# Attention scores as fp32 matmuls on 32-row groups instead of bf16 part stacks

## What was changed

The stacks, the splits and the scratch tensors in DRAM are gone. The projections keep their plain order of features, and each group of 32 rows of the two 128-row halves holds two heads (four of the last attention, whose key weights are repeated four times). ScalarE writes one version of the queries for each head of a group, with a scale and a bias that are zero on the other heads' rows. Score matmuls take 32 rows in fp32; in the second pass one matmul of 512 columns does two heads. The maxima are subtracted there by a bf16 matmul of 32 rows in all four attentions; before, the last two had them folded into the stack as two rows. VectorE's handling of the maxima has a new order, 0/1 columns (part) make the query scales, TURNS is written anew without the steps s, S and F, and the output weights of the last attention are reordered on the host.

```diff
+def head(a, i, j, v):
+    return 8 * i + 2 * j + v if ATT[a][1] == 16 else 16 * i + 4 * j + v
+def row_tiles(a):
+    versions = range(2) if ATT[a][4] == 2 * S else range(0, ATT[a][1] // 8, 2)
+    return [(qc, i, j, v) for qc in range(C) for i in range(C) for v in versions for j in range(4)]
+def pairs(a, g):
+    if ATT[a][1] == 16:
+        return [(g // 2, 2 * (g % 2) + n, 0) for n in range(2)]
+    i, jj, w = g // 4, g // 2 % 2, g % 2
+    return [(i, 2 * jj + n, 2 * w) for n in range(2)]
+def at_max(i, j, v):
+    return 16 * (v % 2) + 4 * j + 2 * i + v // 2
...
+        def rows(self, a):
+            v = ATT[a][1] // 8
+            q = self.qs[:, 0:C * v * S].rearrange("p (i v t) -> p i v t", i=C, v=v)
+            k = self.ks[:, 0:C * ATT[a][4]].rearrange("p (i t) -> p i t", i=C)
             return q, k
...
-                dq = z.scr_q.rearrange("r (d h) t -> r d (h t)", d=hd)
...
-                yield f"s{a}"
-                sp.wait_ge(z.q_parts.sem, z.q_parts.at(it, a + 1))
-                sp.dma_start(z.scr_q.rearrange("r (c p) t -> p r c t", p=P),
-                             qparts.rearrange("p (r c t) -> p r c t", r=3, c=2)).then_inc(z.scr_out.sem, 16)
-                sp.wait_ge(z.scr_out.sem, z.scr_out.at(it, 2 * a + 1))
-                at = 0
-                for part, n in SPLIT:
-                    sp.dma_start(qs[at:at + n * hd, :, :].rearrange("p h t -> p (h t)"),
-                                 dq[part].partition_broadcast(n)).then_inc(z.stk_in.sem, 16)
-                    at += n * hd
-                yield f"S{a}"
...
-                sp.wait_ge(z.k_parts.sem, z.k_parts.at(it, a + 1))
-                if kvh * hd == H:
-                    sp.dma_start(z.scr_k[a].rearrange("r (c p) t -> p r c t", p=P),
-                                 kparts[:, 0:6 * keys].rearrange("p (r c t) -> p r c t", r=3, c=2)
-                                 ).then_inc(z.scr_out.sem, 16)
...
-                sp.wait_ge(z.scr_out.sem, z.scr_out.at(it, 2 * a + 2))
...
-                for _, n in SPLIT:
-                    sp.dma_start(ks[at:at + n * hd, :, :].rearrange("p h t -> p (h t)"),
-                                 dk[0:n * hd, :]).then_inc(z.stk_in.sem, 16)
-                    at += n * hd
...
-                qs, ks = z.stacks(a)
...
-                rows = FOLD_AT if a in FOLD else NB * hd
-                full_rows = rows + 2 if a in FOLD else rows
+                qs, ks = z.rows(a)
                 nch = keys // P
                 per = h // kvh
                 ht = 512 // keys
-                for i in range(TILES[a]):
+                for i, (qc, ic, j, v) in enumerate(row_tiles(a)):
                     yield f"A{a}.{i}"
                     if i == 0:
-                        pe.wait_ge(z.stk_in.sem, z.stk_in.at(it, STACKED[a]))
-                    qc, h0 = divmod(i * ht, h)
+                        pe.wait_ge(lin_act.sem, lin_act.at(it, LIN_OUT[z.s, KEYS_IN[a]]))
                     n = T_OFF[a][z.s] + i
                     if n >= 2:
                         pe.wait_ge(sA_max.sem, sA_max.at(it, n - 1))
-                    for j in range(ht):
-                        mm = pe.matmul(psA[n % 2][:, j * keys:j * keys + keys],
-                                       qs[0:rows, h0 + j, qc * P:qc * P + P], ks[0:rows, (h0 + j) // per, :],
-                                       start=True, stop=True)
+                    for u in range(ht):
+                        mm = pe.matmul(psA[n % 2][:, u * keys:u * keys + keys],
+                                       qs[32 * j:32 * j + 32, ic, v + u, qc * P:qc * P + P],
+                                       ks[32 * j:32 * j + 32, ic, :], start=True, stop=True)
                     mm.then_inc(sA_full.sem, 1)
                 yield f"M{a}"
                 pe.wait_ge(z.nm_ok.sem, z.nm_ok.at(it, a + 1))
                 t = lin(it, z, name + "_m")[:, :].bitcast(BF)
-                for qc in range(C):
-                    mm = pe.transpose(t[:, qc * P:qc * P + P], z.mtok[:, qc * P:qc * P + P], identb[:, :])
+                for v in range(2):
+                    for qc in range(C):
+                        mm = pe.transpose(t[:, v * S + qc * P:v * S + qc * P + P],
+                                          z.mtok[:, (2 * qc + v) * P:(2 * qc + v) * P + P], identb[:, :])
                 mm.then_inc(lin_full.sem, 1)
                 tiles = [(g, s, c, pr) for g in range(h // 4) for s in range(nch // 2)
...
                 def raw(i):
                     g, s, c, pr = tiles[i]
+                    ic, j, v = pairs(a, g)[pr]
                     n = T_OFF[a][z.s] + i
                     t = psB[n % 3]
                     if mode == "add":
                         pe.wait_ge(z.sB_pre.sem, z.sB_pre.at(it, i + 1))
                     elif n >= 3:
                         pe.wait_ge(p_full.sem, p_full.at(it, n - 2))
-                    for j in range(2):
-                        hh = 4 * g + 2 * pr + j
-                        mm = pe.matmul(t[:, j * S:j * S + S], ks[0:full_rows, hh // per, c * P:c * P + P],
-                                       qs[0:full_rows, hh, :], start=(j == 0 and mode != "add"), stop=True,
-                                       skip_group_check=True)
-                    mm.then_inc(sB_raw.sem if mode == "mul" else sB_full.sem, 1)
+                    mm = pe.matmul(t[:, :], ks[32 * j:32 * j + 32, ic, c * P:c * P + P],
+                                   qs[32 * j:32 * j + 32, ic, v:v + 2, :], start=mode != "add", stop=mode == "mul",
+                                   skip_group_check=True)
+                    if mode == "mul":
+                        mm.then_inc(sB_raw.sem, 1)
+                    else:
+                        less_max(t, ic, j, v)
+                def less_max(t, ic, j, v):
+                    r = 2 * ic + v // 2
+                    pe.matmul(t[:, :], hsel[32 * j:32 * j + 32, r:r + 1].broadcast_to([32, P]),
+                              z.mT[32 * j:32 * j + 32, :], start=False, stop=True, skip_group_check=True
+                              ).then_inc(sB_full.sem, 1)
                 def finish(i):
                     g, s, c, pr = tiles[i]
+                    ic, j, v = pairs(a, g)[pr]
                     n = T_OFF[a][z.s] + i
                     t = psB[n % 3]
                     pe.wait_ge(sB_msk.sem, sB_msk.at(it, M_OFF[a][z.s] + i + 1))
                         for r in range(3):
                             pe.matmul(t[:, :], identb[:, :], mp[:, r, c:c + 1, :].broadcast_to([P, 2, S]),
                                       start=False, stop=False, skip_group_check=True)
-                    for j in range(2):
-                        hh = 4 * g + 2 * pr + j
-                        mm = pe.matmul(t[:, j * S:j * S + S], hsel[:, hh:hh + 1].broadcast_to([P, P]), z.mT[:, :],
-                                       start=False, stop=True, skip_group_check=True)
-                    mm.then_inc(sB_full.sem, 1)
+                    less_max(t, ic, j, v)
                 def product(r):
...
-                        for j in range(4):
-                            hh = 4 * g + j
-                            src = pt_tile(n, 2 * c + j // 2)[:, (j % 2) * S:(j % 2) * S + S]
-                            mm = pe.matmul(psO[32 * j:32 * j + 32, 0:S], z.value_columns(a, 2 * s + c, hh // per), src,
+                        for u in range(4):
+                            ic, j, v = pairs(a, g)[u // 2]
+                            src = pt_tile(n, 2 * c + u // 2)[:, (u % 2) * S:(u % 2) * S + S]
+                            mm = pe.matmul(psO[32 * u:32 * u + 32, 0:S],
+                                           z.value_columns(a, 2 * s + c, head(a, ic, j, v + u % 2) // per), src,
...
-            def queries(it, z, n, col, scale):
-                affine(it, z, n, c2(z.qf), lambda i: scale, lambda i: pscl[:, col + i:col + i + 1])
+            def queries(it, z, n, a):
+                t = full(it, z, n)
+                qs = z.rows(a)[0]
+                nv, sc, bi = ATT[a][1] // 8, (0, 0, 2, 4)[a], 4 * a
+                for i in range(C):
+                    for v in range(nv):
+                        ins = act.activation(qs[:, i, v, :], t[:, i * S:i * S + S], ACT.Identity,
+                                             bias=q_bias[:, bi + nv * i + v:bi + nv * i + v + 1],
+                                             scale=q_scale[:, sc + v:sc + v + 1])
...
-            def split_q(it, z, a, n):
-                dve.wait_ge(lin_act.sem, lin_act.at(it, LIN_OUT[z.s, n]))
-                qp = z.parts(a)[0].rearrange("p (r n) -> p r n", r=3)
-                split3(lambda i: link(it, i), [qp[:, r, :] for r in range(3)], z.qf, z.qf).then_inc(z.q_parts.sem, 1)
-            def split_k(it, z, a, n, rows, words):
-                dve.wait_ge(lin_act.sem, lin_act.at(it, LIN_OUT[z.s, n]))
-                kp = z.parts(a)[1][0:rows, 0:3 * words].rearrange("p (r n) -> p r n", r=3)
```

(135 more changed lines are left out.)

75 lines of the change are left out of this document (4 added, 71 removed), and 21 rows, old and new, of the table TURNS.

## What the kernel has to compute

```python
# attentions: heads, key heads, head width, keys, mask
#   self   16, 16, 16, 256   s * mask - 10000 * (1 - mask)
#   cross  16, 16, 16, 256   s * mask - 10000 * (1 - mask)
#   latent 16, 16, 16, 512   keys where the mask is 0 are left out
#   group  32,  8,  8, 256   s + mask, 4 query heads to a key head
scores = jnp.einsum('bhqd,bhkd->bhqk', q, k) * scale
probs = jax.nn.softmax(masked(scores), axis=-1)
ctx = jnp.einsum('bhqk,bhkd->bhqd', probs, v)
...
```

## Baseline

| | before |
|---|---|
| time, median of 3 | 1518.4 us (1517.87 to 1525.23) |
| span of the profiled execution | 1517.9 us |
| TensorE (PE) busy | 977.3 us, 64% |
| VectorE (DVE) busy | 859.3 us, 57% |
| ScalarE (ACT) busy | 453.8 us, 30% |
| moved by DMA | 75.94 MB, mean 50 GB/s |
| instructions | 18651 |

### Profiler output for the unedited kernel

The page is one execution under the profiler, slowest core; times in us unless marked ns, Lnnn a source line. Parts: engine busy times, 40 slices in busy tenths (PEclk is TensorE's granted clock), DMA queues, the critical chain, the costliest instruction groups (busy, mean ns, idle before and its releaser), DMA issues.

```text
span 1517.9 us, 18651 instructions
## 1 busy us (share of the span) xinstructions
PE 977.3 (64%) x5552; PEld 610.2 (40%) x5552; DVE 859.3 (57%) x2452; ACT 453.8 (30%) x838; POOL 92.2 (6%) x117
## 2 busy tenths in 40 slices
PE   3366456783786747787642854478837857577866
PEld 2134233571244523455530432345612535235655
DVE  4666446544832457777654665374447226577774
ACT  1013112630373228421120221126304722473102
POOL 3000010020001100000010000100200011000000
PEclk9579588996699859998775886788957989699987
DMA  7312121045202120000033021300442021100000
GB/s 229 88 22 72 47 70 25 1 141 114 46 16 60 55 73 2 1 1 1 0 103 93 1 90 29 94 1 1 156 101 44 15 86 66 36 2 1 0 0 14
DMA packets 45348, 75.94 MB, mean 50 GB/s; under 512 B 5456, under 2 KB 36304, under 8 KB 42616
## 3 DMA queue, kind: packets, MB, share of 16 engines
q1 hardware_dynamic: 38208, 48.85, 12.8%
q0 software_dynamic: 6464, 23.73, 4.6%
q10 hardware_dynamic: 576, 2.13, 0.4%
HBM read 60.25 MB, written 14.25 MB: 49 GB/s over the span
## 4 chain that ended last, share of the span: by engine, by line
PE 33%; DMA 28%; DVE 19%; issue 10%; ACT 5%; SPq 4%; DVEq 0%; POOL 0%; ACTq 0%; POOLq 0%
PE psL L605 6%; DMA scr_q<-stk 5%; PE psO L721 5%; PE psA L659 4%; PE psB L687 3%; DVE psA L1266 3%; PE psL L612 3%; DMA scr_k0la<-stk 3%; PE psL L768 3%; DMA scr_k1la<-stk 2%; DMA scr_k0ca<-stk 2%; DMA scr_k0sa<-stk 2%; DMA scr_k1sa<-stk 2%; DMA scr_k1ca<-stk 2%; SPq L427 2%
## 5 line engine op out<-in xcount | busy, mean ns | idle before, releaser
L1266 DVE CUSTOM_DVE_ANT_0 psA<-psA,pm 128x256 f32<-128x256 f32 (+1 forms) x512 | 239.4, 517 | 214.6 <-PE psA L659 207.4
L659 PE MATMUL psA<-stk 96*128 96x256 bf16 (+1 forms) x640 | 182.0, 372 | 272.8 <-DVE rmax L1266 68.7
L990 ACT ACTIVATE pt<-psB 128x512 f32<-128x512 f32 x320 | 186.5, 599 | 427.4 <-PE psB L705 328.0
L659 PEld LDWEIGHTS psA<-stk 96*128 96x128 bf16 x640 | 56.5, 109 | 382.0 <-issue 172.8
L687 PE MATMUL psB<-stk 98*128 98x256 bf16 (+1 forms) x768 | 155.2, 298 | 44.9 <-DMA stk<-mT 21.8
L605 PE MATMUL psL<-actT,place 128*128 128x256 f32 x448 | 122.5, 425 | 15.8 <-DVE actT L1428 5.7
L721 PE MATMUL psO<-pt,pm 128*32 128x256 f32 x1536 | 113.3, 417 | 8.1 <-ACT oh L1008 4.2
L687 PEld LDWEIGHTS psB<-stk 98*128 98x128 bf16 (+1 forms) x768 | 70.6, 105 | 105.2 <-issue 34.8
L605 PEld LDWEIGHTS psL<-actT,place 128*128 128x128 f32 x448 | 91.9, 213 | 35.9 <-issue 14.7
L1221 DVE TENSOR_TENSOR res<-psL,res 128x512 f32<-128x512 f32 x24 | 16.6, 692 | 137.2 <-PE psL L768 105.1
L523 POOL TENSOR_TENSOR rstd<-veps,mhalf 128x2 f32<-128x2 f32 x28 | 19.7, 702 | 1179.8 <-DVE veps L1207 948.5
(11 more groups left out here) (183 smaller groups left out, 1439.5 us busy)
## 6 DMA issues: line engine op xcount, KB each, us to landing
scr_q<-stk SPq DMA_DIRECT2D x16, 384.0 KB, 2.8
stk<-scr_q SPq DMA_DIRECT2D x16, 384.0 KB
stk<-scr_q SPq DMA_DIRECT2D x16, 256.0 KB
place<-in_W_w POOLq DMA_DIRECT2D x4, 1024.0 KB, 6.5
place<-in_W_m POOLq DMA_DIRECT2D x4, 1024.0 KB, 6.7
place<-in_W_w_qkv POOLq DMA_DIRECT2D x3, 768.0 KB, 4.7
stk<-scr_q SPq DMA_DIRECT2D x16, 128.0 KB
place<-in_W_w_kv POOLq DMA_DIRECT2D x3, 512.0 KB, 5.6
```

Source lines behind the costliest of these rows:

```text
L659: mm = pe.matmul(psA[n % 2][:, j * keys:j * keys + keys], qs[0:rows, h0 + j, qc * P:qc * P + P], ks[0:rows, (h0 + j) // per, :], start=Tru ...
L990: act.activation(pt_tile(r, i % 4), psB[n % 3][:, :], ACT.Exp, bias=bias).then_inc(p_full.sem, 1)
L1266: ins = dve.tensor_tensor_reduce(t, t, madd, 1.0, NEG, ALU.add, ALU.max, z.rmax[:, qc * 32 + h0 + j:qc * 32 + h0 + j + 1])
```

## A guess before measuring

The prediction took the bounce of scratch stacks through DMA as the bound: 1518 - 485 (waits) + 110 (work beneath) + 190 (TensorE) = 1333 us, between 1230 and 1460 us.

## On the chip

Slower: a run takes 23.4% more time than it did.

The kernel with the change takes 1873.2 us (median of 6 runs, 1869.53 to 1885.09) against 1519.7 us before: a ratio of 1.2336, 95% interval 1.2287 to 1.2384. It is slower by 354 us. The forecast was 1333 us.

What follows compares the result with a forecast made beforehand.

Steps and rivals of the forecast that it cites:

- the 190 us of the forecast: Added TensorE score and maxima time on the path: 190 us, above 160 us because full-height matmuls in between prevent some overlap.
- Removing the bounce: Scratch-stack writes and reads: DMA and SyncE waits of about 485 us go, an estimated 110 us of other-stream work returns.
- One behind the other: Both score passes on TensorE: 1,536 fp32 units without overlap would cost 840 us, 503 more than before.
- Neighbouring tiles in different 32-row groups overlap: Score matmuls on TensorE: if two overlap, scores cost about 420 us and TensorE gains some 160 us.
- the price of the forecast: Score matmuls on TensorE with two overlapping: 273 ns per 256 columns, from projection matmuls at 547 ns.
- The added subtractions of the maxima: Last two attentions: 256 added bf16 matmuls with the maxima cost TensorE about 80 us.
- VectorE gives up the splits: VectorE loses two subtractions and two casts, about 75 us; it stays below TensorE, so nothing more is counted.
- The way to the other side: Scores on TensorE: row groups never overlap, some 420 us reach the path, about 1563 us; chance of slower 0.11.

## Looking back

### Why the prediction was wrong

The main cause of the measured 354 us is the time that TensorE spends on the scores: 817 us in place of 307. In fp32 on 32 rows they cost 2.7 times what they cost in bf16 on the same rows (302 us of TensorE, and the kernel took 1443.8 us). On top of it TensorE got the half clock for most of the time: its mean granted clock was 0.709, and 0.966 with the same matmuls on all 128 rows, where the kernel took 1713.1 us. The experiments split the loss in steps that add up from one kernel to the next (medians):

| kernel | us | step |
|---|---|---|
| before: six-part bf16 stacks bounced through DRAM | 1519.7 | |
| no bounce and no splits, new order of turns, bf16 scores on 128 rows, no added subtractions of the maxima | 1326.8 | -192.9 |
| with the 256 added subtractions of the maxima | 1385.3 | +58.5 |
| fp32 in place of bf16 | 1713.1 | +327.8 |
| 32-row groups in place of 128 rows: the change | 1873.2 | +160.1 |

The order matters somewhat: from bf16 on 32 rows (1443.8 us) to fp32 on 32 rows is +429 us, and 32 rows in place of 128 cost 58 us in bf16. Either way fp32 is the larger part. Against the forecast of 1333 us the miss is 540 us: some 182 us of it are gain that did not come, some 356 us TensorE time on the path beyond the 190 us of the forecast.

- **Removing the bounce gives 485 us less 110 us of other work beneath it, 375 us.** Direction right, size wrong: with the bounce gone, the scores in bf16 on 128 rows and no added subtractions, the kernel gained 193 us, and that includes the splits and the new order of turns. DMA and the SyncE queue had 32% of the chain that ended last, 486 us, and they left it (446 us less), but TensorE, issue, ScalarE, VectorE and an unknown queue took 254 us of that back.
- **One behind the other, the fp32 scores would cost 840 us of TensorE.** Right in size at the full clock: with every score matmul on all 128 rows, at a granted clock of 0.966, they took 791 us.
- **Neighbouring tiles in different 32-row groups overlap and halve the scores to 420 us.** This is the step that failed: they took 817 us. They do overlap. With all scores forced into one row group they took 1299 us and the kernel 2391.6 us, so the overlap saved 37% of their time at about the same low clock, and not half. The Trainium skill, "TensorEngine Tiling (Array Packing)", section Key Properties, says that different tiles can load weights and multiply in parallel. The trace agrees: matmuls of the first and of the second pass on different row groups start at the same time, both at 702.24 us. What the forecast left out is the clock. It took 547 ns for a matmul of the projections, near what these cost with the clock at 0.966 (530 ns), and assumed that this would stay. But over 150 us in which TensorE was busy for 143.4 us with such work, the granted clock was 0.50, and with all 128 rows, busy for 109.8 of 112 us, it was 1.00. At the half clock, two matmuls side by side gained nothing over one behind the other at the full clock: one round took 2.30 us with 32 rows and 2.24 us with 128. Where the changed kernel did get the full clock, the price of the forecast came: in a stretch of 30.8 us with up to four score matmuls at once, 256 columns cost about 250 ns (an estimate, 22.45 us for 90 records of 512 columns), against 273 ns in the forecast and about 570 ns in the stretch of 150 us.
- **What set the clock.** The Trainium skill, "TensorE: Matmul & The Clock Gate", section "What's actually happening", has the clock follow how busy TensorE has been. Read as busy time alone, the trace differs, and it decides: the half clock was granted with TensorE busy for 143.4 of 150 us, and the full one with 29.2 of 30.8 us, in the same kernel. Taking the scores to 128 rows, and nothing else, brought the clock from 0.709 to 0.966. That the rows matter is shown; why the 32-row matmuls of one stretch got the full clock and those of the other did not stays open.
- **190 us of TensorE time reach the path.** Measured, 327.8 + 160.1 + 58.5 = 546.4 us: fp32, rows and subtractions.
- **The added subtractions of the maxima cost about 80 us of TensorE.** Without and with them, in bf16 on 128 rows, TensorE was busy for 991.0 and 1093.1 us, 102 us more, and the kernel took 59 us longer. In the changed kernel the whole group of subtractions takes 175.4 us of TensorE, before it took 55.3 us.
- **VectorE gives up the splits, about 75 us, and nothing follows.** Its busy time fell by 57 us, from 859.3 to 802.6 us, and in the first pass of scores it waited for TensorE for 370 us.
- **The way to the other side, no overlap at all, gives 1563 us.** It was the right side for the wrong reason, and too short: it kept the gain of 375 us from the bounce and the full clock. The overlap was there, and the time was 1873 us all the same; with no overlap at all the kernel took 2391.6 us.

Left open, besides the clock: how much of the 515 ns that 256 fp32 columns cost on 128 rows, against 430 ns where they stand closest (1.29 us for three of them in that run), is change-over between 128-row and 32-row matmuls; and what the bounce is worth by itself, without the new order of turns.

### What to carry to other kernels

A share of the chain of waits is not the price of what its removal gives: here a share of 486 us gave 193 us. Where two streams interleave, ask what stands just behind. Before more columns go to the engine that is already at 64%, multiply them by their cost at the half clock as well as at the full one, and compare. A 32-row matmul that pairs with one neighbour is no bargain if the clock halves: the same matmuls on all 128 rows made the kernel 160 us faster here. That form adds up four groups of heads and is a measurement, not a usable kernel; one with zeros on the other heads' rows would need more versions of the queries from ScalarE, and no run shows its price. And where two groups of instructions run at the same time, their busy times don't add: 483.7 and 509.5 us were 817 us of TensorE, not 993.

### What the runs showed of the hardware

- With scores on 32 rows TensorE got 1.2 GHz over a stretch in which it was busy for 143.4 of 150 us, and, with all scores in one row group and one behind the other, over one with 149.0 of 150 us. On 128 rows the same matmuls ran at 2.4 GHz, busy for 109.8 of 112 us. It is no fixed rule of 32 rows: the changed kernel also got 2.4 GHz for 30.8 us, with up to four such matmuls at once. With 64 rows both levels were granted, 0.50 in one stretch and 0.99 in the next. In bf16 the mean clock was 0.741 with 32 rows and 0.853 with 128.
- fp32 matmuls on different 32-row groups run at the same time, also of different lines and PSUM tiles, up to four at once, and leave two records each. One row group for all: 1299 us of scores; four groups: 817 us.
- The low clock spread to work that shared the stage: the value products, untouched, went from 113.3 to 150.7 us of busy time, and were back at 102.8 us with the scores on 128 rows.
